# Which engine empties the banks of the relative products: ScalarE both, or VectorE one and ScalarE one

## What was changed

VectorE's function `prep` gets a `read_qr` of its own for the even heads' bank, called at the end of units 10, 11, 14 and 15. ScalarE's `read_qr` keeps the odd heads' bank. The waits, the tiles and the columns that are copied are the same. What stores the tiles, and what waits for the banks, is unchanged.

```diff
@@ VectorE @@
+            def read_qr(b, u, t):
+                n = b + LEAD
+                job = (u, "qr", 0)
+                bank = b_pt[bank_of(job)][:, 0, 0:G * FAR].rearrange("p (h r) -> p h r", r=FAR)
+                job_done(v, b, job)
+                need(v, out_qr[t % 2], n, 8 * NT, 16 * (t // 2))
+                need(v, out_0, n, 16 * NQB, 0)
+                nc.vector.tensor_copy(QR0[:, t, 0::2], bank[:, :, 0])
+                nc.vector.tensor_copy(QR[t % 2][:, 0::2, :], bank).then_inc(pt_ev[bank_of(job)], 1)
+
             def prep(b, u):
...
+                if u in (10, 11, 14, 15):
+                    read_qr(b, u, (10, 11, 14, 15).index(u))
@@ ScalarE @@
             def read_qr(b, u, t):
                 n = b + LEAD
-                for hf in range(2):
-                    job = (u, "qr", hf)
-                    bank = b_pt[bank_of(job)][:, 0, 0:G * FAR].rearrange("p (h r) -> p h r", r=FAR)
-                    job_done(act, b, job)
-                    need(act, out_qr[t % 2], n, 8 * NT, 16 * (t // 2))
-                    need(act, out_0, n, 16 * NQB, 0)
-                    nc.scalar.activation(QR0[:, t, hf::2], bank[:, :, 0], ACT.Copy)
-                    nc.scalar.activation(QR[t % 2][:, hf::2, :], bank, ACT.Copy).then_inc(pt_ev[bank_of(job)], 1)
+                job = (u, "qr", 1)
+                bank = b_pt[bank_of(job)][:, 0, 0:G * FAR].rearrange("p (h r) -> p h r", r=FAR)
+                job_done(act, b, job)
+                need(act, out_qr[t % 2], n, 8 * NT, 16 * (t // 2))
+                need(act, out_0, n, 16 * NQB, 0)
+                nc.scalar.activation(QR0[:, t, 1::2], bank[:, :, 0], ACT.Copy)
+                nc.scalar.activation(QR[t % 2][:, 1::2, :], bank, ACT.Copy).then_inc(pt_ev[bank_of(job)], 1)
```

## The computation

```python
idx = jnp.clip(pos[None, :] - pos[:, None], -MAX_REL, MAX_REL) + MAX_REL
rk2 = rel_k[idx]
rv2 = rel_v[idx]
attn1 = jnp.einsum('bhqd,bhkd->bhqk', q, k)
attn2 = jnp.einsum('bhqd,qkd->bhqk', q, rk2)
attn = jax.nn.softmax((attn1 + attn2) / scale, axis=-1)
```

## Where the time went without the edit

| what | value |
|---|---|
| median of 3 runs | 2386.11 us (2382.93 to 2386.49) |
| the profiled execution's own time | 2381.51 us |
| its span, from the first to the last instruction | 2379.7 us |
| mean granted TensorE clock | 0.966 of full speed |
| attend, first exponential of row 0 to that of row 14 | 92.7 to 1304.6 us |
| busy over the whole span | PE 88%, DVE 78%, ACT 67%, POOL 43% |

### Profiler output for the unedited kernel

One profiled execution on the slowest core, in us unless ns is written; L12 is line 12 of the kernel. 1 busy time (PEld: TensorE's weight loads), 2 busy tenths in 40 slices (PEclk: granted clock), 3 DMA queues, 4 the chain that ended last, 5 costly groups with the idle time before them and its releaser, 6 DMA issues. The chain is left out here.

```text
span 2379.7 us, 77272 instructions
## 1 busy us (share of the span) xinstructions
PE 2097.2 (88%) x27816; PEld 1436.8 (60%) x27816; DVE 1854.2 (78%) x4151; ACT 1591.6 (67%) x4178; POOL 1030.8 (43%) x1270
## 2 busy tenths in 40 slices
PE   3498898889888899889898887699999969999999
PEld 1366666666666666666666665366666636665665
DVE  1388889889988988988988986477676647777777
ACT  2387888888888888888888875477777642232222
POOL 3346656656665665665666553010010013333331
PEclk7699999999999999999999998699999979999999
DMA  3355655656665665665665543000100020100100
GB/s 115 97 126 136 158 141 136 155 150 134 149 151 143 137 151 137 140 159 135 135 159 145 119 107 60 27 28 27 35 31 26 26 72 27 31 26 26 38 28 18
DMA packets 571232, 228.63 MB, mean 96 GB/s; under 512 B 465590, under 2 KB 543030, under 8 KB 566326
## 3 DMA queue, kind: packets, MB, share of 16 engines
q1 hardware_dynamic: 514102, 190.53, 33.7%
q10 hardware_dynamic: 56832, 34.09, 4.8%
HBM read 129.61 MB, written 94.90 MB: 94 GB/s over the span
## 5 line engine op out<-in xcount | busy, mean ns | idle before, releaser
L834 ACT ACTIVATE a_probs<-a_bank_s,a_neg_max 128x512 f32<-128x512 f32 x1024 | 698.2, 694 | 140.2 <-DVE a_neg_max L666 138.2
L666 DVE TENSOR_REDUCE a_neg_max<-a_bank_s 128x2 f32<-128x1024 f32 x512 | 627.0, 1225 | 55.3 <-ACT a_probs L834 0.9
L467 PE MATMUL a_bank_pt<-a_ident,a_probs 128*128 128x128 f32 x4096 | 589.1, 283 | 69.5 <-ACT a_feat_t L849 38.8
L467 PEld LDWEIGHTS a_bank_pt<-a_ident,a_probs 128*128 128x128 f32 x4096 | 439.4, 142 | 204.7 <-issue 93.3
L808 ACT ACTIVATE a_probs_t<-a_bank_pt 128x512 f32<-128x512 f32 x512 | 311.6, 609 | 95.8 <-PE a_bank_pt L467 77.8
L648 DVE COPY a_probs_t<-a_bank_pt 128x512 f32<-128x512 f32 x512 | 350.3, 684 | 17.1 <-PE a_bank_pt L467 7.2
L489 PE MATMUL a_bank_o<-a_probs_t,a_v 128*32 128x128 f32 x8192 | 277.9, 276 | 1.7 <-DVE a_probs_t L648 0.3
L1557 ACT ACTIVATE e_gate<-e_bank_g 128x512 f32<-128x512 f32 x144 | 85.9, 597 | 274.9 <-PE e_bank_g L1496 274.9
L489 PEld LDWEIGHTS a_bank_o<-a_probs_t,a_v 128*32 128x32 f32 x8192 | 209.7, 110 | 55.3 <-issue 50.5
L631 DVE TENSOR_TENSOR a_bank_s<-a_bank_s,a_win 128x144 f32<-128x144 f32 (+2 forms) x640 | 161.2, 271 | 99.0 <-PE a_bank_s L455 95.8
L956 POOL TENSOR_TENSOR a_win<-a_raw,a_band 128x1152 f32<-128x1152 f32 x64 | 168.7, 2637 | 159.8 <-issue 81.4
(11 more groups left out here) (167 smaller groups left out, 3552.2 us busy)
## 6 DMA issues: line engine op xcount, KB each, us to landing
scr_probs<-a_probs SPq DMA_DIRECT2D x512, 72.0 KB, 3.0
a_raw<-scr_qr SPq DMA_DIRECT2D x256, 96.0 KB
scr_qr<-a_qr ACTq DMA_DIRECT2D x64, 320.0 KB, 4.1
a_feat<-scr_probs SPq DMA_DIRECT2D x256, 78.0 KB, 2.6
a_left<-scr_probs SPq DMA_DIRECT2D x256, 64.0 KB, 2.4
scr_parts<-a_sp ACTq DMA_DIRECT2D x96, 128.0 KB
scr_parts<-a_sp SPq DMA_DIRECT2D x48, 128.0 KB
a_q<-scr_parts SPq DMA_DIRECT2D x32, 192.0 KB
```

Of the source, the lines that this page charges most:

```text
L467: ins = nc.tensor.transpose(b_pt[bank_of(job)][:, 0, t * P:(t + 1) * P], probs[(u - 1) % 4][:, j, MAX_REL + t * P:MAX_REL + (t + 1) * P], ...
L666: nc.vector.tensor_reduce(neg_max[:, 2 * pair:2 * pair + 2], b_s[:, 2 * pair:2 * pair + 2, :], AX.X, ALU.max, negate=True).then_inc(max_ok, 1)
L834: nc.scalar.activation(probs[u % 4][:, j, MAX_REL:MAX_REL + S], b_s[:, j, :], ACT.Exp, bias=neg_max[:, j:j + 1], accum_out=sums[:, t, PLAC ...
```

## Timing with the edit

About level: a run takes 0.4% less time than it did.

The changed kernel takes 2374.16 us (median of 10 runs, 2367.69 to 2383.47), the kernel before 2384.52 us beside it (10 runs, 2382.07 to 2386.49). The ratio is 0.996, with a 95% interval of 0.9945 to 0.9975: faster, by 6 to 13 us. The profiled execution after took 2374.07 us with a span of 2372.3; before it was 2381.51 and 2379.7.

The account below looks back on a forecast made before the run. No engine was full, so the wait ending last in a unit counts, in a loop through VectorE, ScalarE and TensorE. 14 x (0.27 + 0.26) = 7.4 us and 1.2 make 8.6 off the 2386.11 median: 2377.5 us, range 2371.8 to 2386.7.

Parts of the forecast that it names:

- The price on VectorE: VectorE's two copies of 8 and 320 columns take 0.48 us of its order, bounds 0.39 and 0.64.
- The cover after units 10 and 14: VectorE's idle time before the window add hides the reading; cost 0.01 us, at most 0.17.
- Unit 11: Even bank freed early, TensorE's 0.31 us wait for the relative tile gone; gain taken as 0.27 us a row.
- a sign that the prediction had named: Window add starting 0.1 us or more later after each product would show the forecast wrong, VectorE bound.
- VectorE as the bound: Rival, chance 0.12: between first half's completion and window add, each touched unit pays 0.17 us; 2394.4 us, slower.
- The row's end: After unit 15 TensorE's 0.59 us wait for the relative tile goes; gain 0.26 us a row.
- one more sign that the prediction had named: TensorE's wait replaced by one for VectorE's half would show the forecast wrong.
- Unit 14: After unit 14 the freed ScalarE time gains nothing that lasts, since VectorE's next maximum is unmoved.
- the rival that ScalarE is the bound: Chance 0.05: all 21.8 us taken from ScalarE come back, plus 1.2 ahead of the steady part; 2363.1 us.
- Ahead of the steady part: Two halves read side by side in four readings almost in series; loads and first scores earlier, 1.2 us gained.
- The sum: Fourteen rows of 0.27 and 0.26 us give 7.4 us, plus 1.2 ahead of the steady part: 8.6 us.
- The gain is eaten: Rival, chance 0.25: copies some 0.1 us later, VectorE passes this on; 3.0 us gained in all, 2383.1 us.

Follow-up runs that it names:

- Experiment 5: Changed kernel, but VectorE copies only the 8 first columns of the even bank, its copy of 320 columns left out: 2371.06 us, ratio 0.9935.
- experiment 4: Changed kernel, but VectorE makes its two copies twice, first to a spare tile: 2392.87 us, ratio 1.005.
- Experiment 6: Kernel before, ScalarE reading both banks, with unit 15's stores of the middle parts issued after the reading: 2373.93 us, ratio 0.9955.
- experiment 2: Changed kernel, but VectorE reads the even bank only after units 10 and 14, ScalarE both banks after 11 and 15: 2383.97 us, ratio 1.0008.
- experiment 8: Changed kernel with unit 15's stores issued after ScalarE's reading of the odd bank: 2371.87 us, ratio 0.996.
- Experiment 3: Changed kernel, but ScalarE makes its two copies of the odd bank twice, first to a spare tile: 2376.71 us, ratio 0.998.
- experiment 10: Changed kernel, but VectorE reads only for the two rows prepared ahead of the steady part, ScalarE reads both banks from then on: 2385.40 us, ratio 1.0014.
- the control: The changed kernel run and profiled once more with no edit: 2375.39 us, ratio 0.9962.
- experiment 1: Changed kernel, but VectorE reads the even bank only after units 11 and 15, ScalarE both banks after 10 and 14: 2373.65 us, ratio 0.9966.
- Experiment 7: Kernel before, with VectorE reading the even bank only after units 10 and 14 and unit 15's stores issued after ScalarE's reading: 2369.07 us, ratio 0.9947.

## Looking back

### Why the prediction was right, and where it was not

The forecast was 2377.5 us, within 2371.8 to 2386.7, and faster by over 0.2% as likeliest; 2374.16 came out. Against the runs beside it the change is worth 10.4 us, where 8.6 were forecast; the other 1.6 us of the difference come from the three runs before, whose median of 2386.11 lies above the 2384.52 of ten. The terms came out like this.

*The price on VectorE: right.* 0.48 us for two copies was taken, 0.46 to 0.50 measured (from the first copy's start to the add's). The prediction had weighed this with the Trainium skill (Perfetto Trace Analysis, Optimizing Scalar/DVE Operations), whose overheads of 125 and 51 ns gave an estimate of 0.54 us. The trace agrees with its direction, since ScalarE's two copies take 0.39 us of its order (671.16 to 671.55); the difference is about 0.1 us where the figures of the Trainium skill make 0.15.

*The cover after units 10 and 14: right.* The add starts 1.32 us after the products, 0.01 later, as worked out. Experiment 5 shows that nothing more would come of a shorter reading there, and experiment 4 that this idle time is good for one reading and not for two.

*Unit 11: the mechanism right, the term too small.* Forecast 0.27, measured 0.38 us in the median and 0.35 in the seventh row. VectorE's order came out as worked out: its last copy stands 5.02 us after the products of unit 10 (668.90 less 663.88; worked out 674.61 less 669.59), and from there to the add it took 1.63 us (668.90 to 670.53) where the prediction had 1.65. So the add comes 6.65 us after the products, where it came 6.98 before (676.57 less 669.59). The 0.31 that the prediction found this way it cut by up to 0.05 for a late start from unit 10; measured, that is 0.01. The rest is that the unit before took 5.61 to 5.85 us from row to row and the seventh row, on which the working rests, is short with 5.67; after the change it is 5.32 or 5.33 in every row. On TensorE more was gained than could arrive. With the wait of 0.31 gone the eight transposes are one run of 1.09 us, where two fours take 2 x 0.66, so the last of them ends 2.26 us after the products (666.14) and not 2.79 (672.38). ScalarE's copy then waits for nothing, and the next products come 5.08 us after those of unit 10, not 5.51: 0.43 sooner, where the prediction had taken the wait as worth its own 0.31. VectorE could not follow: the add stands 1.57 us behind the products of unit 11 and 1.61 behind those of unit 15 (692.30 less 690.69), 0.10 and 0.14 more than before. This is a sign that the prediction had named for VectorE as the bound. At these two places VectorE now ends last, as experiment 5 confirms, in which the add is back at 1.47 us after unit 11; against the kernel before, the add is earlier all the same.

*The row's end: right in size, the cause not given.* Forecast 0.26, measured 0.30 less 0.02. Of TensorE's 0.59 us a rest of 0.2 at most is left, for VectorE's half: one more sign that the prediction had named, in small. The prediction had the wait and its end, but not its cause: it said nothing of why the bank comes later there than after unit 10. ScalarE's reading starts behind its own store issues, and with both banks to read the even one is late. Experiment 6 gets the same 0.29 with no bank moved, experiment 2 makes it worse by leaving this place alone and shortening the unit ahead of it, and experiment 8 shows that the two cures do not add.

*Unit 14: wrong.* "The freed ScalarE time gains nothing that lasts" was argued from VectorE's maximum, which indeed did not move: in the seventh row it starts 3.94 us after the products of unit 14 before (695.60 less 691.66) and 3.93 after (689.54 less 685.61). But the other end of the chain moved. ScalarE was through with the probabilities' copy sooner, the products of unit 15 came 5.08 us after those of unit 14 instead of 5.39, and 0.20 us a row stayed. Experiment 3 takes them away again by giving ScalarE its work back. So the rival that ScalarE is the bound, at 0.05, was true for one unit of sixteen.

*Ahead of the steady part: a term that is not shown to have arrived.* Forecast 1.2 us; the loads were issued 1.5 us sooner, and the first exponential came 0.5 us sooner, within the scatter that experiment 10 shows.

*The sum.* By periods the steady part should have given 14 x 0.85 = 11.9 us, against 7.4 forecast. In the profiled execution it gave 8.5: single late units took 3.2 us more than before. At the two row boundaries with late features alone unit 0 is 1.55 and 2.04 us over its median. Another 3.3 us went behind attend. The control's steady part is 13.6 us shorter, with none of the waits for features in it, so what that one execution gave back is not a lasting part of the change; behind attend it has 917.6, the same loss. So the total came close to the forecast partly by luck: larger gains in each row than forecast, nothing sure ahead of the steady part, and some us lost where nothing had been costed.

*The rivals.* VectorE as the bound did not come, but stands one reading further on (experiment 4). The Trainium skill (Perfetto Trace Analysis, Optimizing Scalar/DVE Operations) says that moving work from a saturated VectorE to ScalarE may make sense, which would have spoken against this edit. Here VectorE at 89% took more work and the time fell, because it was idle at just these places. "The gain is eaten" did not come either: the copies are not late, and the late features of the first profile are absent from the control.

*What stays open.* The periods say that the full change should beat its half in experiment 1, and the stores of experiment 6, by 7.6 us; the medians say 0, and by the widths of the intervals that is good to 4 or 5 us. Part is found behind attend (914.9 and 916.5 us in those two, 917.7 in the changed kernel); the rest is not accounted for. No kernel tried here is shown to beat the changed one. Experiment 7 has the lowest ratio of those that compute the whole, but its interval overlaps.

### What to carry to other kernels

Before moving work to the busier engine, look at where that engine is idle and for how long: 0.68 us of idle time took in a reading of 0.48 for nothing, 0.53 us took it in for some 0.1, and a second reading of 0.48 cost 0.43 to 0.48 at all four places. When a waiting bank is the trouble, look first at why its reader starts late: here the reader's own queue was issuing stores, and moving three of them behind the reading was worth as much at that place as a second engine. And look for what is late next: in several profiles with a shorter row boundary a load that had come in time no longer did, though in the control it still does.

### What the runs showed of the hardware

Behind the wait of 1.03 us in experiment 2 more was lost than its length. Six of the thirteen boundaries were followed by a stretch in which TensorE's granted clock was 0.50, the lower of its levels, and in each of them unit 0 took 1.5 us more. The waits ahead of these six are 1.03 to 2.14 us. A wait alone does not decide it: the other seven boundaries have no such stretch after 0.90 to 1.23 us, and in experiment 7 TensorE waited 2.45 us for features at 961.23 and none followed. The kernel before has one such boundary, the first, with a wait of 2.10 us and 7.92 us in unit 0.

Behind the last exponential of attend the code and the work are the same in all kernels, yet this part takes from 914.4 to 919.7 us. Its stretches at a granted clock of 0.50, added up from each trace, come to 80.6 us in the kernel before (914.4 us), 86.3 in the changed one (917.7) and 91.2 in experiment 3 (919.7). That goes with the time over these three, but not in every run (76.3 and 916.1 in experiment 7). Nothing was run to tell what sets it.

The wait of 0.31 us between two runs of four transposes was worth 0.54 us to TensorE: 2 x 0.66 and 0.31, against 1.09 for the eight in one run (units 10 and 11). A wait read from the idle time in brackets can thus be worth more than its length; the ends of TensorE's products are modelled in the profile.
